# Expert results scattered to their tokens' rows block by block, with the blocks' order of work moved

## The edit

The result of each block is scattered by GpSimd straight to rows of a table YT that is ordered by token and choice; there is no gather, and SyncE loads each unit's results with one plain transfer. For that, each token row carries two more numbers: the number of its first-choice expert (a block of another expert holds the token's second choice), and its own target row; a row that no token took keeps a filler target (FREE) behind the tokens' rows. One VectorE operation per block makes the target indices (DIX). There is one token table per layer. Beside that: three shared tiles instead of two stand before the second layer's blocks; the routing table and the second half's weights are computed in the next step of the shared expert; the first half's scatter runs in steps 0 to 3 of the tiles that follow; each block step turns the hidden rows before the down product and the next tokens; and the weight splits are placed elsewhere (one per two blocks instead of one per block in the run of blocks).

```diff
-PRE = 2
+PRE = {2: 2, 3: 3}
+ROW = D + 2
...
+        XS = [nc.dram_tensor(f"xs_rows{m}", [ROWS, ROW], F32, kind="Internal").ap() for m in range(2)]
+        YT = nc.dram_tensor("yt_rows", [2 * ROWS + 2 * TOK, D], F32, kind="Internal").ap()
...
-        SIXTH = [("g", j) for j in range(JF - JS, E)] + [("n", j) for j in range(JF - 2, E)]
+        SIXTH = [("g", j) for j in range(JF - JS, E)]
+        N_AT = 4
...
# SyncE: tables, loads, results
-            for table in (XS, YS):
-                sp.dma_start(table.rearrange("(p a r) d -> p a (r d)", p=P, r=4),
-                             ROUT[:, 0:4 * D].rearrange("p (o n) -> p o n", o=1)
-                             .broadcast_to([P, ROWS // P // 4, 4 * D])).then_inc(dma_z, 16)
+            for table in XS:
+                t3 = table.rearrange("(a p) d -> p a d", p=P)
+                sp.dma_start(t3[:, :, 0:D + 1], ROUT[:, 0:D + 1].rearrange("p (o n) -> p o n", o=1)
+                             .broadcast_to([P, ROWS // P, D + 1])).then_inc(dma_z, 16)
+                sp.dma_start(t3[:, :, D + 1:ROW], FREE[:, :].rearrange("p (a o) -> p a o", o=1),
+                             allow_slow_non_contiguous=True).then_inc(dma_z, 16)
...
+                for b in range(NBK):
                     g = NBK * m + b
+                    row = sp.value_load(TBL[0:1, 1, b:b + 1], min_val=0, max_val=ROWS // P - 1)
                     after(sp, xb_turned, g - 2)
-                    sp.dma_start(XB[:, g % 3, :], XS[ds(at[b] * P, P), :]).then_inc(xb_in[g % 3], 16)
-                def store(b):
-                    g = NBK * m + b
-                    sp.wait_ge(ye_copied, g + 1)
-                    sp.dma_start(YS[ds(at[b] * P, P), :], YB[:, g % 3, :]).then_inc(yb_out[g % 3], 16)
+                    after(sp, dix_done, g - 2)
+                    sp.dma_start(XB[:, g % 3, :], XS[m][ds(row * P, P), :]).then_inc(xb_in[g % 3], 16)
+                for i in range(3):
+                    sp.wait_ge(yb_out[i], 16 * slot_total(i, m))
+                for u in range(NB):
+                    sp.dma_start(YG[u // UPH][:, u % UPH], YT[2 * ROWS + 4 * P * u:2 * ROWS + 4 * P * (u + 1), :]
+                                 .rearrange("(t p k) d -> p t k d", t=2, k=2)).then_inc(gathered[u], 16)
...
# GpSimd
-            def gather(m):
-                for i in range(3):
-                    pool.wait_ge(yb_out[i], 16 * slot_total(i, m))
-                for u in range(NB):
-                    for t in range(2):
-                        for k in range(2):
-                            pl.indirect_dma_start(YG[u // UPH][:, u % UPH, t, k, :], None, YS,
-                                                  bass.IndirectOffsetOnAxis(ap=IDX[:, k, 2 * u + t:2 * u + t + 1], axis=0),
-                                                  bounds_check=ROWS - 1).then_inc(gathered[u], 16)
+            def results(m, b):
+                g = NBK * m + b
+                pool.wait_ge(ye_copied, g + 1)
+                pool.wait_ge(dix_done, g + 1)
+                pl.indirect_dma_start(YT, bass.IndirectOffsetOnAxis(ap=DIX[:, b:b + 1], axis=0), YB[:, g % 3, :], None,
+                                      bounds_check=2 * ROWS + 2 * TOK - 1).then_inc(yb_out[g % 3], 16)
...
-            for b in range(8):
-                if b < 4:
-                    prepare1(b)
-                split(*split_d(b))
-            gather(0)
+            scatter(3, 1)
+            for i in range(4):
+                prepare1(i)
+            for b in range(NBK):
+                results(0, b)
+                if 2 <= b < 18 and b % 2 == 0:
+                    split(*split_d(b // 2 - 1))
...
             run_glu(pool, 3, 0, glu_step, glu_side)
-            gather(1)
+            scatter(6, 1)
+            for b in range(NBK):
+                results(1, b)
...
# ScalarE, blocks
                 for i in range(NBK + 2):
                     if i < NBK:
                         gate_tanh(i)
+                    if 1 <= i <= NBK:
+                        hidden_high(i - 1)
                     if i >= 2:
                         result(i - 2)
                     if i + 2 < NBK:
                         tokens_high(i + 2)
-                    if 1 <= i <= NBK:
-                        hidden_high(i - 1)
-                    if m == 0 and 2 <= i < 10:
-                        split(*split_d(i - 2))
+                    if m == 0 and 2 <= i < 18 and i % 2 == 0:
+                        split(*split_d(i // 2 - 1))
...
# VectorE, routing: the routing table becomes a function of its own
+                link(v.tensor_tensor(SLB, EQ[:, 0], KB[:, 0:E].rearrange("p (o e) -> p o e", o=1)
+                                     .broadcast_to([P, TPH, E]), ALU.mult))
+                first = XN[:, UPH * hf:UPH * hf + UPH, :, D:D + 1].rearrange("p u t n -> p (u t) n")
+                link(v.tensor_reduce(first, SLB, AX.X, ALU.add))
                 v.tensor_copy(IDX[:, :, TPH * hf:TPH * hf + TPH], SF).then_inc(idx_done, 1)
-                if not hf:
-                    return
-
-                dve.wait_ge(slotted, at // 2)
+
+            def routing_table(m):
+
+                dve.wait_ge(slotted, m + 1)
...
                         for u in range(UPH):
                             add_shared(f - 2, u)
+                        routing_table(f - 2)
+                    if j == 1:
+                        routing_weights(*ROUTED[2 * f - 3])
...
-                if t in ROUTED and 3 <= j < 6:
-                    (routing_ranks, routing_slots, routing_weights)[j - 3](*t)
+                if t in ROUTED and j == 3:
+                    routing_ranks(*t)
+                if t in ROUTED and j == 5:
+                    routing_slots(*t)
+                    if t[1] == 0:
+                        routing_weights(*t)
...
# VectorE, blocks
+                def target(b):
+                    g = NBK * m + b
+                    dve.wait_ge(xb_in[g % 3], 16 * (slot_uses(g) + 1))
+                    v.scalar_tensor_tensor(DIX[:, b:b + 1], XB[:, g % 3, D:D + 1], BLK[:, 0, b:b + 1],
+                                           XB[:, g % 3, D + 1:D + 2], ALU.not_equal, ALU.add).then_inc(dix_done, 1)
...
                     if i < NBK:
                         hidden(i)
-                    if i + 2 < NBK:
-                        tokens_low(i + 2)
                     if 1 <= i <= NBK:
                         hidden_low(i - 1)
+                    if i + 2 < NBK:
+                        target(i + 2)
+                        tokens_low(i + 2)
...
# TensorE, blocks
                 for i in range(NBK + 2):
                     if i < NBK:
                         gate_up(i)
+                    if 1 <= i <= NBK:
+                        turn_hidden(i - 1)
                     if i >= 2:
                         project(i - 2)
                     if i + 2 < NBK:
                         turn_tokens(i + 2)
-                    if 1 <= i <= NBK:
-                        turn_hidden(i - 1)
```

More of the change, by code:

```diff
@@ L118, in macaron @@
         XT = sb("XT", [P, 2, KD, TOK], F16)
-        XN = sb("XN", [P, NB, 2, D], F32)
+        XN = sb("XN", [P, NB, 2, ROW], F32)
         BST = sb("BST", [P, NB, 2, 6], F32)
@@ L166, in macaron @@
         TBL = sb("TBL", [P, 2, 24], I32)
+        DIX = sb("DIX", [P, 24], I32)
+        IDP = sb("IDP", [P, ROWS // P + TT], I32)
+        FREE = sb("FREE", [P, ROWS // P], F32)
         WK = sb("WK", [P, 2, TT], F32)
@@ L179, in macaron @@
         O1S = WA[:, 2304:2304 + TT * D].rearrange("p (t n) -> p t n", t=TT)
[L181 to L187, removed]
+        XB = WA[:, 4352:4352 + 3 * ROW].rearrange("p (i n) -> p i n", i=3)
+        YB = WA[:, 5132:5900].rearrange("p (i n) -> p i n", i=3)
+        XTB = WA[:, 5900:6412].bitcast(F16).rearrange("p (a s k t) -> p a s k t", a=2, s=2, k=KD)
+        HTB = WA[0:KH, 6412:6924].bitcast(F16).rearrange("p (a s k t) -> p a s k t", a=2, s=2, k=2)
+        YG = [w[:, 6928:8976].rearrange("p (u t k n) -> p u t k n", u=UPH, t=2, k=2) for w in (WA, WB)]
+        XS = [nc.dram_tensor(f"xs_rows{m}", [ROWS, ROW], F32, kind="Internal").ap() for m in range(2)]
+        YT = nc.dram_tensor("yt_rows", [2 * ROWS + 2 * TOK, D], F32, kind="Internal").ap()
         ROPE0 = sb("ROPE0", [P, 2, S], F32)
@@ L229, in macaron @@
         rows_zero, iota_done, base_set = sem("rows_zero"), sem("iota_done"), sem("base_set")
+        dix_done = sem("dix_done")
         scattered = [sem(f"scattered{i}") for i in range(2)]
@@ L328, in macaron @@
         FIFTH = [("c", j) for j in range(JS)] + [("g", j) for j in range(JF - JS)]
-        SIXTH = [("g", j) for j in range(JF - JS, E)] + [("n", j) for j in range(JF - 2, E)]
+        SIXTH = [("g", j) for j in range(JF - JS, E)]
+        N_AT = 4
         ORDER = [("a", j) for j in range(JF)] + [("b", j) for j in range(JF)]
         for step in range(JF):
-            ORDER += [FIFTH[step]] + ([("n", step - 2)] if step >= 2 else [])
-        ORDER += SIXTH + [("d", j) for j in range(8)]
```

(90 more changed lines are left out.)

16 lines of the change are left out of this document (5 added, 11 removed).

## The computation

```python
def _L1_ffn_ref(hidden_states, gate_w, w_gate, w_up, w_down, sw_gate, sw_up, sw_down, shared_gate_w):
    E, K = (8, 2)
    x = hidden_states
    logits = jnp.einsum('bsh,eh->bse', x, gate_w)
    probs = jax.nn.softmax(logits, axis=-1)
    top_w, top_i = jax.lax.top_k(probs, K)
    top_w = top_w / jnp.sum(top_w, axis=-1, keepdims=True)
    ...
    g = jnp.einsum('bsh,ehi->besi', x, w_gate)
    u = jnp.einsum('bsh,ehi->besi', x, w_up)
    h = jax.nn.silu(g) * u
    expert_out = jnp.einsum('besi,eih->besh', h, w_down)
    moe_out = jnp.einsum('besh,bse->bsh', expert_out, combine)
    sh = jax.nn.silu(x @ sw_gate) * (x @ sw_up)
    shared_out = sh @ sw_down
    shared_gate = jax.nn.sigmoid(x @ shared_gate_w)
    return moe_out + shared_out * shared_gate
...
x = x + 0.5 * _L0_ffn_ref(_layernorm(x), ...)
x = x + _L0_attn_ref(_layernorm(x), ...)
x = x + 0.5 * _L0_ffn_ref(_layernorm(x), ...)
x = x + 0.5 * _L1_ffn_ref(_layernorm(x), ...)
x = x + _L1_attn_ref(_layernorm(x), ...)
x = x + 0.5 * _L1_ffn_ref(_layernorm(x), ...)
```

## Baseline

| | us |
|---|---|
| time, median of 3 runs | 890.73 (890.39 to 892.46) |
| profiled execution's own time | 887.51 |
| its span | 885.7 |
| busy: TensorE matmul | 722.8 (82%) |
| busy: VectorE | 621.2 (70%) |
| busy: ScalarE | 454.4 (51%) |
| busy: GpSimd | 397.9 (45%) |
| mean granted TensorE clock | 0.913 of full speed |

### Profiler output for the unedited kernel

How to read it: one execution, slowest core, us unless ns; L and a number is a source line. 1 busy time by engine, 2 the same in 40 slices (tenths; PEclk the granted TensorE clock), 3 DMA queues, 4 the chain that set the end, 5 groups by cost and what they waited for, 6 DMA issues and landing times. The chain is left out here.

```text
span 885.7 us, 17508 instructions
## 1 busy us (share of the span) xinstructions
PE 722.8 (82%) x5515; PEld 487.4 (55%) x5515; DVE 621.2 (70%) x1376; ACT 454.4 (51%) x1033; POOL 397.9 (45%) x401
## 2 busy tenths in 40 slices
PE   6889789999889999698976887664896798758883
PEld 3555357777456777354543555333785685436642
DVE  5989868777867787699756554534888695835535
ACT  3435667787667786364322454224666473314531
POOL 4644856766756665385444420743007301230025
PEclk8999989999999999999988899876898698979986
DMA  9999000000000000300001332200000100023313
GB/s 374 316 418 411 23 0 1 0 0 1 1 1 0 0 0 1 113 1 1 24 25 47 95 99 78 83 19 1 1 2 1 48 2 1 1 84 102 103 58 121
DMA packets 36432, 58.83 MB, mean 66 GB/s; under 512 B 11026, under 2 KB 28562, under 8 KB 35858
## 3 DMA queue, kind: packets, MB, share of 16 engines
q1 hardware_dynamic: 32866, 49.49, 15.5%
q0 software_dynamic: 3072, 8.39, 3.0%
q10 hardware_dynamic: 432, 0.15, 0.1%
HBM read 27.87 MB, written 30.15 MB: 66 GB/s over the span
## 5 line engine op out<-in xcount | busy, mean ns | idle before, releaser
L1458 PE MATMUL PS<-XT,WA 128*128 128x512 f16 x432 | 101.1, 382 | 0.0
L603 POOL TENSOR_TENSOR ARENA<-ARENA,ST 128x512 f32<-128x512 f32 x64 | 66.6, 1041 | 67.8 <-DVE ST L1248 67.8
L714 ACT ACTIVATE ARENA<-T 128x512 f16<-128x512 f32 (+1 forms) x56 | 35.2, 629 | 105.1 <-DVE T L1142 90.8
L1458 PE MATMUL PS<-WA,ARENA 128*128 128x256 f16 (+2 forms) x960 | 70.3, 215 | 15.2 <-DVE ARENA L1151 14.2
L1458 PEld LDWEIGHTS PS<-WA,ARENA 128*128 128x128 f16 x960 | 57.6, 98 | 31.4 <-DVE ARENA L1151 18.8
L1458 PE MATMUL PS<-XT,WC 128*128 128x512 f16 x264 | 67.7, 411 | 6.5 <-DVE T L1135 5.2
L561 POOL DMA_INDIRECT WA<-ys_rows,IDX x16 | 17.3, 1081 | 114.4 <-DMA ys_rows<-WA 110.1
L1458 PEld LDWEIGHTS PS<-XT,WA 128*128 128x128 f16 (+1 forms) x432 | 42.7, 99 | 45.0 <-issue 1.9
L1458 PE MATMUL PS<-KVR,ARENA 128*128 (+1 forms) x384 | 59.3, 283 | 6.4 <-DVE ARENA L1220 4.1
L1228 DVE TENSOR_REDUCE ST<-PS 128x2 f32<-128x512 f32 x64 | 44.0, 687 | 28.8 <-PE PS L1458 28.0
L747 ACT ACTIVATE ARENA<-PS,ST 128x256 f32<-128x256 f32 x128 | 59.4, 471 | 8.6 <-DVE ST L1231 8.4
(11 more groups left out here) (179 smaller groups left out, 1839.2 us busy)
## 6 DMA issues: line engine op xcount, KB each, us to landing
xs_rows<-ROUT SPq DMA_DIRECT2D x1, 9216.0 KB, 26.6
ys_rows<-ROUT SPq DMA_DIRECT2D x1, 9216.0 KB, 48.9
WA<-xs_rows SPq DMA_DIRECT2D x46, 128.0 KB, 2.0
ys_rows<-WA SPq DMA_DIRECT2D x46, 128.0 KB, 1.7
WB<-wb_dram SPq DMA_DIRECT2D x1, 4096.0 KB, 21.8
WC<-wc_dram SPq DMA_DIRECT2D x1, 2304.0 KB, 26.9
WA<-wa_dram SPq DMA_DIRECT2D x4, 512.0 KB, 7.6
WA<-wa_dram SPq DMA_DIRECT2D x1, 2048.0 KB, 13.1
```

What stands on the lines that cost most here:

```text
L603: pl.tensor_tensor(pr, pr, rs.broadcast_to([P, 2, S]), ALU.mult).then_inc(norm_done, 1)
L714: sc.activation(HH[r, a, 0, :], T3[r, :], ACT.Copy).then_inc(hid_hi, 1)
L1458: ins = te.matmul(dst, left(a), right(b), start=first and n == 0, stop=last and n == 2, skip_group_check=True)
```

## Timing with the edit

The edit saved 3.7% of the run time.

The changed kernel takes 856.57 us (median; 855.78 to 861.63) against 890.56 us: ratio 0.9632, 95% interval 0.9587 to 0.9676, so about 33 us less. Its profiled execution took 856.04 us, with a span of 854.2 us, 31.5 us under the span before.

A forecast was written before the change was run, and what follows sets the result against it. The two runs of 23 expert blocks and what follows each were taken to carry the change, with TensorE's waits and tiles setting the time; 11 + 4 + 8 + 5 = 28 us off 890.7 gave 862 us, range 848 to 878.

The forecast's parts named there:

- the block step: Inside both runs of 23 expert blocks: TensorE's 0.30 us wait goes, period 2.48 to about 2.2 us; 11 us counted of 13.
- the starts of the two runs: Ahead of each run: routing table and weights leave the path ahead of the scatter, about 2 us per run, 4 in all.
- behind the second run: After the second run: shared tiles end about 16.5 us behind the blocks, not 20.8; kernel ends some 8 us earlier relatively.
- behind the first: After the first run: GpSimd no longer held by the gather, TensorE's tiles set the time, about 5 us earlier.
- the result scatter fits under the period: In each block step: the result scatter, 1.0 us of GpSimd per block, and the extra column operation fit under the period.
- The risk named (906 us): In the runs: result buffers held 9.5 us until stores land, period 3.2 us, 33 us more, about 906 us; slower 0.06.

## Review

### Why the prediction was right, and which of its steps missed

The prediction was 862 us (848 to 878) from 890.7, by 28 us in four terms: 11 for the block step, 4 for the starts of the two runs, 8 behind the second run and 5 behind the first. The kernel took 856.6 us. That the total fell so near is in part luck. Cut by stretches, the profiles give 2.0 us for the block step (6.0 less 4.0), 3.7 for the starts, 8.9 and 6.1 behind the runs; beside these, 17.3 us were gained in a stretch that no term covered and 6.5 lost in another, and the errors had opposite signs.

**What made the kernel faster.** The gain of about 33 us has three main sources. (1) The order inside the block step: put back alone, the kernel took 871.3 us, 12.6 us more. (2) The places of the weight splits in the feed-forward ahead of the experts: put back in the changed kernel with the scatter in one piece, it took 866.8 us, 8.9 us more; moved alone in the kernel before, they brought 7 us at the end (883.5 us). (3) Shorter ways out of the two runs, by 6.1 and 8.9 us in the traces, from the missing gather and, in the second, the third shared tile; with the gather put back they were 5.8 and 7.2 us longer again. The part that gives the change its name is worth nothing as a whole as it stands: with stores and gather put back the kernel took 857.2 us, the same. Scattering the results saves 13 us behind the runs and costs as much in the first run. That cost is mainly one of order and not of the scatter itself: with GpSimd's share of each weight split moved ahead of the result scatter the kernel took 845.7 us, 12 us less than with the gather. The new places of the routing, and one split per two blocks instead of one per block, were not undone by themselves.

**The block step (11 us) had the right mechanism and the wrong sum.** It was said that one gate-and-up product between turning the hidden rows and using them was too little, that the wait of 0.30 us would go, and the period fall from 2.48 to about 2.2 us. The wait went, and the two runs together would take 11.6 us more with the old order (75.1 and 62.2 us against 68.1 and 57.6). But the second run became 6.0 us shorter and the first 4.0 us longer. The step that failed is "the result scatter fits under the period". In the first run GpSimd also does a share of a weight split every second block, and the change queues it behind a result scatter. That scatter waits for ScalarE's copy of the same step, and ScalarE's next split waits for GpSimd's share: a loop through two in-order programs that costs 2.5 us in each of seven steps and makes them up to 4.0 us long. With GpSimd's share ahead of the scatter the first run took 56.5 us instead of 68.1, and the kernel 845.7 us. In the second run, which has no splits, the scatters still cost about 2 us (57.6 against 55.3 us with plain stores); which wait they lengthen was not found.

The Trainium skill, page "Perfetto Trace Analysis", section "DMA Instruction — SWDGE (GPSIMD)", says that the profile's end of such a GpSimd transfer is when its descriptors are made, not when the data has moved. The trace agrees: in the kernel before, the last scatter ahead of the first run occupied GpSimd for 0.97 us from 483.10, and its data landed 2.41 us after that start, 1.4 us after GpSimd's end, as the chain of waits has it:

```profile
483.10 2.41 DMA xs_rows<-XN,IDX
```

The 0.97 us, with 0.30 us to the next one, is what GpSimd's program pays for a transfer, and here the order of that program decided.

**The starts of the runs (4 us) came out, but most of the earlier start of the first run had no term.** The forecast was 2 us per run, from taking the routing table and weights off the way to the scatter. From the token transposition that the last routing reads to the run's start, the second run gained 2.6 us (35.0 to 32.4) and the first 1.1 us (33.8 to 32.7); that the routing's places did it was not tested. But the first run started 18.4 us earlier, and 17.3 us of that lie ahead of this transposition, in a feed-forward 40 to 120 us further back that the prediction did not read: ScalarE waited 6.7 us for the transfer of the experts' down weights, since their first split stood in tile 2 (TensorE idle 6.00 us), and GpSimd came to the first half's scatter only after the last splits, so that the next hidden tile waited for eight transfers (TensorE idle 4.79 us). Behind each idle stretch a group of products took 2.74 us instead of 1.47. Moving only the splits in the kernel before removed both stalls and started the first run 12.8 us earlier, so this is most of it. With the down weights' splits alone put back the changed kernel took 862.8 us, 5.9 more. Doing the scatter in one piece behind the last tile changed nothing (855.8 us): the scatter spread over four tiles and the new split places cure the same stall.

**The attention between the runs took 6.5 us more, which no term foresaw.** Its second half holds a stop of VectorE of about 3 to 4 us that the profile of the kernel before lacks. Moving the splits alone in the kernel before brought the stop as well (3.95 us), so it does not come from the new transfers; there it took back 6 of the 12.8 us. In the changed kernel some 2 us of the 6.5 had been lost before the stop. What the stop waits for is open.

**Behind the runs (8 and 5 us) the sum was right.** Measured: 8.9 and 6.1 us. With the gather gone the shared tiles set the end: the last additions follow the last product at once. The prediction had the shared tiles end 16.5 us behind the blocks instead of 20.8, both counted from the first shared product; so counted it is 16.4 us, and from the last down product 16.9 instead of 21.3. That the third tile ahead of the second run saves a whole tile behind it holds at equal clock. With two tiles ahead the end came 25.7 us behind the blocks, and in three kernels with three tiles ahead 21.5 to 21.6 us, all four at a granted clock of 1.00 (the upper of the two levels, 2.4 GHz) for the first 12 us there. The changed kernel's own profile has 0.65 in a window of 4 us at that place and took 24.3 us, so that in it the clock hid most of the tile. Kernels with the same code there differ by this much, and the prediction had no clock in its sum.

**The risk named (906 us) did not come.** It wanted steps of 3.2 us, each result buffer being held 9.5 us; the second run's steps are 2.3 to 2.4 us. Whether a shorter wait for a buffer is in the 2 us that the scatters cost that run is open, as the profile gives no landing time for them.

### What to carry to other kernels

List everything that a diff moves, and read the timeline of each engine at each of those places, far ahead of the named change too: a split or a copy moved by two tiles can free a wait of 6 us in another engine's program. When a new instruction goes into an in-order program, look for loops with what already stands there: if its input comes from an engine that waits for something queued behind it, put the older work first. A change of many parts should be undone part by part, as a part that wins in one stretch and loses the same in another looks like nothing. And before a difference of 1 to 3 us in a stretch is laid to an edit, compare the granted clock there and the same stretch in other kernels that have the same code.

### What the runs showed of the hardware that was not expected

The stop of VectorE in the attention's second half is in the profile of all nine kernels other than the kernel before, at the same reciprocal, for 1.85 to 4.35 us, in one of them after another stop of 1.56 us; the profile puts it down to no engine of this core:

```profile
689.29 0.18 DVE L1378 RECIPROCAL R<-PS 128x4 f32<-128x4 f32 x1 [3.22 <-remote]
```

At that time GpSimd issues the eight token scatters of the second layer. The kernel before issues them in the same place and has no such stop in its one profile, so the scatters alone are no explanation; no run separated them from it.
